# Graph attention, one core: key tiles in cycles of three instead of four, exponentials in pairs, and the output copy on VectorE

**Trace summary.** The page is one execution under the profiler, slowest core; times in us unless marked ns, Lnnn a source line. Parts: engine busy times, 40 slices in busy tenths (PEclk is TensorE's granted clock), DMA queues, the critical chain, the costliest instruction groups (busy, mean ns, idle before and its releaser), DMA issues. The chain is left out here.

```text
span 10765.9 us, 531572 instructions
## 1 busy us (share of the span) xinstructions
PE 10242.4 (95%) x215026; PEld 5684.4 (53%) x215026; DVE 10236.5 (95%) x10586; ACT 10255.0 (95%) x7639; POOL 5904.6 (55%) x3135
## 2 busy tenths in 40 slices
PE   6699999999899999999989999999998999999998
PEld 3355555555555555555545555555554555555555
DVE  8799999999899999999989999999998999999997
ACT  5699999999899999999989999999998999999996
POOL 4355555555455555555545555555554555555553
PEclk9799999999999999999999999999999999999999
DMA  8211111111211111111121111111111111111113
GB/s 266 99 39 39 38 37 39 39 38 38 75 34 39 37 39 39 39 37 39 39 70 38 38 39 39 38 38 39 39 52 57 38 39 39 37 38 39 39 37 92
DMA packets 326837, 532.07 MB, mean 49 GB/s; under 512 B 40015, under 2 KB 282198, under 8 KB 319958
## 3 DMA queue, kind: packets, MB, share of 16 engines
q1 hardware_dynamic: 326750, 530.76, 14.9%
HBM read 437.70 MB, written 92.91 MB: 49 GB/s over the span
## 5 line engine op out<-in xcount | busy, mean ns | idle before, releaser
L749 DVE TENSOR_TENSOR arena<-scores,arena 128x834 f32<-128x834 f32 x10240 | 9771.1, 1019 | 304.8 <-PE scores L679 245.2
L829 POOL TENSOR_TENSOR arena<-arena 128x834 f32<-128x834 f32 x3072 | 5786.8, 1884 | 4587.8 <-ACT arena L806 4587.8
L800 ACT ACTIVATE arena<-arena 128x2502 f32<-128x2502 f32 (+1 forms) x3584 | 7829.9, 2204 | 85.7 <-DVE arena L749 85.3
L679 PE MATMUL scores<-queries,keys 75*32 75x512 bf16 (+1 forms) x106496 | 7137.9, 341 | 134.8 <-ACT arena L806 107.5
L700 PE MATMUL acc<-arena,values 128*9 128x209 f32 (+1 forms) x106496 | 7116.8, 339 | 53.1 <-ACT arena L800 2.3
L679 PEld LDWEIGHTS scores<-queries,keys 75*32 75x32 bf16 x106496 | 2726.1, 96 | 2497.7 <-DVE arena L749 777.0
L700 PEld LDWEIGHTS acc<-arena,values 128*9 128x9 f32 x106496 | 2688.5, 90 | 2158.1 <-ACT arena L800 608.5
L806 ACT ACTIVATE arena<-scores 128x834 f32<-128x834 f32 x3072 | 2657.0, 865 | 23.5 <-PE scores L679 23.0
L657 PE MATMUL scores<-ident,nat 128*128 128x128 f32 x384 | 64.0, 341 | 179.2 <-ACT arena L760 91.3
L234 POOL TENSOR_TENSOR arena<-nat,arena 128x1024 bf16<-128x1024 f32 x52 | 110.8, 2131 | 144.2 <-ACT arena L316 144.1
L789 ACT COPY attended_sb<-acc 105x209 f32<-105x209 f32 x512 | 174.4, 341 | 5.8 <-PE acc L700 5.8
(11 more groups left out here) (79 smaller groups left out, 758.8 us busy)
## 6 DMA issues: line engine op xcount, KB each, us to landing
keys<-qk_pieces SPq DMA_DIRECT2D x1536, 156.0 KB
queries<-qk_pieces SPq DMA_DIRECT2D x1536, 39.1 KB
values<-values SPq DMA_DIRECT2D x512, 117.0 KB, 4.9
qk_pieces<-arena SPq DMA_DIRECT2D x13, 3072.0 KB, 15.0
values<-arena SPq DMA_DIRECT2D x26, 1152.0 KB, 7.1
nat<-in_adj SPq DMA_DIRECT2D x16, 1663.5 KB, 17.3
attended<-attended_sb SPq DMA_DIRECT2D x1024, 7.3 KB
attended<-attended_sb SPq DMA_DIRECT2D x1024, 7.3 KB
```

The source lines that it names most:

```text
L679: last = nc.tensor.matmul(scores[QR * c:QR * (c + 1), path.slot(t), a:a + w], keys[b][:, t * P + QR * c:t * P + QR * (c + 1)], queries[b][ ...
L749: nc.vector.tensor_tensor(xd[:, path.buffer(b, t), :], scores[:, path.slot(t), 0:W], bias[:, t, :], ALU.add).then_inc(biased, 1)
L800: nc.scalar.activation(e, e, ACT.Exp).then_inc(exped, 1)
L829: nc.gpsimd.tensor_tensor(e[:, :], e[:, :], bias[:, t, :], ALU.mult).then_inc(factored, 1)
```

**Starting point.**

- median of 3 runs: 10767.48 us (10764.63 to 10767.64)
- the profiled execution, its own time: 10767.71 us
- its span: 10765.9 us
- TensorE busy: 10242.4 us (95%)
- VectorE busy: 10236.5 us (95%)
- ScalarE busy: 10255.0 us (95%)
- GpSimd busy: 5904.6 us (55%)
- additions of bias, L749, VectorE: x10240, 1019 ns each
- multiplications, L829, GpSimd: x3072, 1884 ns each

**Reference program.**

```python
h = relu(layernorm(x))
q, k, v = ((h @ W.T).reshape(d, n, 8) for W in (Wq, Wk, Wv))
a = jnp.einsum('dnh,dmh->dnm', q, k) * scale + adj + adj
a = jax.nn.softmax(a, axis=2)
out = jnp.einsum('dnm,dmh->dnh', a, v)
return x + out.reshape(n, 8 * d) @ Wo.T
```

**Modification.** Every third tile is factored instead of every fourth: 8 factored and 18 direct tiles in a batch instead of 6 and 20. Direct exponentials take two tiles in an instruction instead of three, in a ring of six pairs instead of three groups of three. The copy of `acc` goes from ScalarE to VectorE, ahead of the tenth addition of the next batch. A part has 832 columns instead of 834; the last part overlaps the one before by one. The parts of the load and store program are unrolled, and the last row tile of a part is turned with 96 rows.

```diff
-STEP = N // PARTS
-W = N - (PARTS - 1) * STEP
+W = (N + PARTS - 1) // PARTS
+STARTS = [min(part * W, N - W) for part in range(PARTS)]
...
-RING = 3
-XD, XG = 11, 3
+XD, XG = 12, 4
+EVERY = 3
...
-        self.kind = ["g" if factored and t % 4 == 3 else "d" for t in range(NT)]
+        self.kind = ["g" if factored and t % EVERY == EVERY - 1 else "d" for t in range(NT)]
...
-        self.group, self.ring = (3, RING) if factored else (2, 2)
+        self.group, self.ring = (2, 6) if factored else (2, 2)
...
+        self.take_at = 9 if factored else 7
...
-            n, full = self.before(t, "g"), self.ng // RING * RING
-            return (b * full + n) % RING if n < full else RING
+            return (b * self.ng + self.before(t, "g")) % XG
...
-        with sp.Fori(0, PARTS - 1) as part:
+        for part in range(PARTS):
             attend_part(part)
-        attend_part(PARTS - 1, last=True)
...
-                rows = rows_of[j]
+                turned_rows = max(rows_of[j], 96)
...
     def vector(dve):
...
+            def take(pair, b):
+
+                dve.wait_ge(weighed, (part * D + pair * 2 + b + 1) * NT + CREDIT)
+                dve.wait_ge(out_stored[b], (part * HALF + pair) * (16 * CH) + START)
+                nc.vector.tensor_copy(attended[b][0:96 + VC, :], acc[0:96 + VC, b, 0:CHW]).then_inc(acc_free[b], 1)
+
+            def batch(pair, b, previous):
+                before = part * D + pair * 2 + b
+                direct = [t for t in range(NT) if path.kind[t] == "d"]
+                for n, t in enumerate(direct):
+                    if n == path.take_at and previous is not None:
+                        take(*previous)
+                    dve.wait_ge(scored, before * NT + t + 1 + CREDIT)
+
+                    dve.wait_ge(weighed, before * NT + path.weighed_since(b, t) + CREDIT)
+                    nc.vector.tensor_tensor(xd[:, path.buffer(b, t), :], scores[:, path.slot(t), 0:W], bias[:, t, :],
+                                            ALU.add).then_inc(biased, 1)
...
     def scalar(act):
...
-            def take(pair, b):
-
-                act.wait_ge(weighed, (part * D + pair * 2 + b + 1) * NT + CREDIT)
-                act.wait_ge(out_stored[b], (part * HALF + pair) * (16 * CH) + START)
-                nc.scalar.copy(attended[b][0:96 + VC, :], acc[0:96 + VC, b, 0:CHW]).then_inc(acc_free[b], 1)
-
-            def batch(pair, b, previous):
+            def batch(pair, b):
                 before = part * D + pair * 2 + b
-                for n, unit in enumerate(path.exps):
-                    if n == 7 and previous is not None:
-                        take(*previous)
+                for unit in path.exps:
```

More of the change, by code:

```diff
@@ L433, in __init__ @@
         self.ahead = 9 if factored else 4
-        assert 2 * self.full % self.ring == 0
+        self.take_at = 9 if factored else 7
+        assert 2 * self.full % self.ring == 0 and 2 * self.ng % XG == 0
         self.groups = [tuple(direct[n:n + self.group]) for n in range(0, self.nd, self.group)]
@@ L547, in attention_programs @@
     HALF = D // 2
-    gview = lambda rows, b: nat[b][0:rows, 0:24 * P].rearrange("p (a q c) -> p a q c", q=4, c=P)[:, :, 3, :]
+    gview = lambda rows, b: nat[b][0:rows, 0:24 * P].rearrange("p (a q c) -> p a q c", q=EVERY, c=P)[:, :, EVERY - 1, :]
     rows_of = [P] * (RT - 1) + [RLAST]
@@ L567, in load_adjacency @@
             sp.dma_start(nat[j % 4][0:rows_of[j], :],
-                         adj[bass.ds(part * STEP + j * P, rows_of[j]), :]).then_inc(nat_loaded[j % 4], 16)
+                         adj[STARTS[part] + j * P:STARTS[part] + j * P + rows_of[j], :]).then_inc(nat_loaded[j % 4], 16)
     def load_batch(sp, d, part, b, loaded, shifted=True):
@@ L575, in load_batch @@
             sp.dma_start(queries[b][r:r + SPLIT * H, :],
-                         qk_d[s, 0, :, bass.ds(d * N + part * STEP, W)].unsqueeze(0).to_broadcast([SPLIT, H, W])
+                         qk_d[s, 0, :, bass.ds(d * N + STARTS[part], W)].unsqueeze(0).to_broadcast([SPLIT, H, W])
                          ).then_inc(loaded, 16)
         if shifted:
-            sp.dma_start(queries[b][0:SPLIT, :], shift_d[:, bass.ds(d * N + part * STEP, W)]).then_inc(loaded, 16)
+            sp.dma_start(queries[b][0:SPLIT, :], shift_d[:, bass.ds(d * N + STARTS[part], W)]).then_inc(loaded, 16)
     BATCH_DMAS = 2 * SPLIT + 1
@@ L592, in sync, with attend_part @@
                 sp.sem_inc(s, START)
-        def attend_part(part, last=False):
+        def attend_part(part):
             def load(pair, b):
@@ L612, in store @@
                     w = CHS[c + 1] - CHS[c]
-                    sp.dma_start(o_d[:, bass.ds(d * N + part * STEP + CHS[c], w)],
+                    sp.dma_start(o_d[:, bass.ds(d * N + STARTS[part] + CHS[c], w)],
                                  attended[b][32 * c:32 * c + VC, 0:w]).then_inc(out_stored[b], 16)
@@ L627, in attend_part @@
                     store(pair - 1, b)
-            if not last:
+            if part + 1 < PARTS:
                 load_adjacency(sp, part + 1, range(2))
@@ L656, in tensor @@
                         cols = min(P, N - t * P)
-                        last = nc.tensor.transpose(group_bank(k)[0:cols, P * (t - t0):P * (t - t0) + rows],
-                                                   nat[j % 4][0:rows, t * P:t * P + cols], ident[0:rows, 0:rows])
+                        last = nc.tensor.transpose(group_bank(k)[0:cols, P * (t - t0):P * (t - t0) + turned_rows],
+                                                   nat[j % 4][0:turned_rows, t * P:t * P + cols],
+                                                   ident[0:turned_rows, 0:turned_rows])
                     last.then_inc(turned, 1)
@@ L737, in vector @@
                 find_maxima_vector(dve, part)
[L738 to L750, removed]
+            def take(pair, b):
[12 more added lines that the diff above has]
+                                            ALU.add).then_inc(biased, 1)
+            dve.wait_ge(copied, (part + 1) * (NG * RT) + NG)
+            batch(0, 0, None)
+            batch(0, 1, (0, 0))
+            with dve.Fori(1, HALF) as pair:
+                batch(pair, 0, (pair - 1, 1))
+                batch(pair, 1, (pair, 0))
+            take(HALF - 1, 1)
     def group_bank(k):
@@ L806, in batch @@
                         nc.scalar.activation(xg[:, first, :], scores[:, path.slot(t), 0:W], ACT.Exp).then_inc(exped, 1)
[L808 to L813, removed]
+            with act.Fori(0, HALF) as pair:
+                for b in range(2):
+                    batch(pair, b)
     def gpsimd(pool):
@@ L849, in find_maxima_sync @@
             sp.wait_ge(m_ready, seen + 1)
-            at = d * N + part * STEP
+            at = d * N + STARTS[part]
             sp.dma_start(shift_d[:, bass.ds(at, (RT - 1) * P)].rearrange("s (r n) -> r s n", n=P),
```

**Effect.** New time over old: 1.0026, so close to no change.

| | before | after |
|---|---|---|
| median | 10766.01 us (10 runs, 10763.75 to 10767.64) | 10793.47 us (10 runs, 10790.03 to 10796.82) |
| ratio to before | | 1.0026, 95% interval 1.0016 to 1.0036 |
| span of the profiled execution | 10765.9 us | 10788.2 us |

What follows compares the result with a forecast made beforehand. ScalarE was taken to bound the steady stretch: 19.42 us of work plus a 0.4 us wait make 19.82 us against 19.57, times 512 batches 100 to 130 us more. Predicted 10,860 us, between 10,740 and 10,950.

Steps and rivals of the forecast that it cites:

- ScalarE sets the pace: Steady stretch: the kernel is bound by ScalarE, with VectorE and TensorE close behind; a batch takes about 19.6 us.
- VectorE leave the path: Steady batch: VectorE drops two of 20 additions of about 1 us, gains a copy, and so no longer limits.
- tile 25 would make ScalarE wait: End of each batch: ScalarE reaches pair (24, 25) after 2.25 us, its addition ends after 2.64; wait 0.4 us.
- the term 9 x 1.50 us of the sum: ScalarE's batch after the change: nine pairs at 1.50 us, plus eight singles at 0.745, make 19.46 us.
- Each instruction costs its length less about 0.12 us: ScalarE exponentials: one of 0.88 us is followed by the next after 0.75 us, so recorded length overstates cost.
- its batch of before: ScalarE before the change: 19.3 us of work and 0.3 us waiting a batch, 19.57 us in the comparison.
- strongest way to the other side: ScalarE's pair costs 1.46 us, wait stays 0.4, batch about 19.5 us, kernel about 10,720 us; chance of faster 0.18.

**Why the time came out 27 us longer, and not about 94.**

The main cause: the change does two things to ScalarE, and they nearly cancel. Moving the copy to VectorE gains 124 us when it is done alone (10641.8 us, where the kernel before took 10765.5 beside it), and 120 us in the changed kernel (10913.4 us with the copy back on ScalarE). The new arrangement of the tiles, with cycles of three, pairs and 832 columns, loses 152 us (10793.5 against 10641.8 us).

By the batch, of which there are 512 (one feature, 26 key tiles each), the growth can be read from ScalarE's starts. A batch took 19.60 us before and takes 19.67 us after:
- The copy's 0.21 us are gone.
- ScalarE's own work without the copy grows from 19.10 us (19.60 less a wait of 0.29 and the copy's 0.21) to 19.30 us (19.67 less a wait of 0.37). That is 0.20 us, 102 us in all. The columns are the same but for 52 a batch; there are four more exponentials, 17 for 13. Up to the next start, singles of 832 columns take 0.743 us, pairs 1.48, groups of three 2.18. From pairs to groups this is 0.70 us for 838 columns, 0.84 ns a column, which leaves 0.09 us for a pair, which is read from SBUF, and 0.05 for a single, which is read from PSUM. This split is worked out from starts and wasn't run by itself. The page "Perfetto Trace Analysis" of the Trainium skill, section "Optimizing Scalar/DVE Operations", gives such a cost as about 93 ns from SBUF and 51 ns from PSUM, and this trace agrees with its 0.09 and 0.05 us.
- Its wait grows from 0.29 us at the first group of a batch, before, to 0.37 us ahead of the last pair, 41 us in all. That the wait counts in full in the changed kernel was shown: with the last pair in two instructions it vanished, and the kernel took 10672.2 us, 121 us less, though it issued 512 instructions more.

Together these are +0.07 us a batch, 36 us in 512, against 27 measured; the first batches of the four parts took 3 us less together, and the rest wasn't located.

Point by point:
- That ScalarE sets the pace was right in the main: what it gains or waits moves the time, by 120 us for the copy and by 121 for the wait. But its one wait is for VectorE, so it doesn't set the pace alone.
- The prediction had VectorE leave the path with two additions fewer. In the changed kernel it waits for scores 89 us in 1000, but ScalarE's one wait of a batch is still for one of its additions. How near VectorE was before wasn't seen: 20 additions and a copy come to 19.1 us of its own work, as much as ScalarE's. What two additions fewer bring was not measured by itself. With 20 additions again, in a cycle of four with pairs, the kernel took 11548.5 us; there four pairs a batch follow another pair directly, and each waits about 0.4 us for VectorE, where the changed kernel has one such place.
- That tile 25 would make ScalarE wait was right, and so was the reason: it must take the slot of factored tile 23, and ScalarE has only one pair to fill the time until scores and addition of tile 25 are done. The wait is 0.37 us, forecast 0.4.
- The step that failed is the price of a pair, the term 9 x 1.50 us of the sum. "Each instruction costs its length less about 0.12 us" was taken from the single exponentials and applied to the one pair of before, recorded as 1619 ns long, which gave 1.50 us. Nine pairs and eight singles then made 19.42 us of own work, after 0.04 for the columns; measured they are 19.30. In the changed kernel, pairs take 1.48 us up to the next start while their recorded lengths run from 1.58 to 1.64 us, so the length less a constant is no measure of what an instruction costs. Not even the start behind the one pair of before would have given it: that pair took 1.51 us up to the next start, and 1.49 in the kernel with only the copy moved (3.69 and 3.67 us from the group ahead of it, less 2.18), so its slot seems to hold a short wait.
- The smaller rest: the forecast's wait was 0.03 us too long, and its batch of before, 19.27 us of work and 0.3 of waiting, came to 19.57 us, where two starts give 19.60. Together a growth of 0.25 us a batch was forecast where it was 0.07; of the difference of 0.18, 0.12 is the price of the instructions.
- The prediction's strongest way to the other side had a pair at 1.46 us, and put the kernel at 10,720 us. The measured 1.48 lies halfway between this and 1.50, and the result about halfway between 10,720 and the forecast 10,860.

**What to carry to other kernels.**

Before judging a change of several parts, price each on the engine that sets the pace: here one part gained 1.15% and the other lost 1.4%, and the sum looks like nothing. Where exponentials of one and of several tiles take turns, look at where two of the longer follow one another: all waits of the paired kernels stood there. And look at what a slot that ScalarE frees must go through, two other engines, before it comes back: a pair of 1.48 us didn't fill that time. Take the price of an instruction from the starts of neighbours in an unbroken run, not from its recorded length.

**What the runs showed of the hardware.**

The recorded length of a ScalarE instruction changed in these runs with what went on around it, while the time to the next start hardly did. The same exponential of 832 columns was 0.85 us long at the start of a batch and 0.90 at its end in the changed kernel, and 0.96 to 1.01 us where the last pair was in two instructions, and in all of these the next instruction started 0.74 to 0.76 us after it. Rows of ScalarE in the latter kernel:

```profile
4014.23 1.73 ACT L806 ACTIVATE arena<-arena 128x1664 f32<-128x1664 f32 x1
4015.71 1.00 ACT L812 ACTIVATE arena<-scores 128x832 f32<-128x832 f32 x1
```

They start 1.48 us apart, and the pair is recorded as 1.73 us long, an overlap of 0.25 us; the pair at 4018.72 in the changed kernel, right after a wait, is 1.59 us long and is followed after 1.50 us. The section "What ACT_TABLE_LOAD costs" of the page "ScalarE: Activation LUTs" of the Trainium skill has instructions back to back overlap by about 93 ns; that is the lower end of what these runs show. Within a batch the length grows from one instruction to the next and falls back at the wait, in the changed kernel as in the one before; where the last pair was in two instructions it falls back behind the last tile of a batch, though no wait is recorded. Why was not tried.

GpSimd's multiplication of 832 columns took 1977 ns on the mean where the one of 834 took 1884 before. That mean of before is a mixture: every third took 1.66 us and the others 2.00. In the changed kernel all take 1.98, and so they do with six instead of eight in a batch (1977 ns in the kernel with the cycle of four), so it isn't their number. ScalarE's starts (0.745 and 0.743 us apart for a single) and VectorE's additions (1019 and 1020 ns) didn't change with it.
